# Products of the identity in TensorE's positions without an FFN step

**Profiler page.** One profiled execution on the slowest core, in us unless ns is written; L12 is line 12 of the kernel. 1 busy time (PEld: TensorE's weight loads), 2 busy tenths in 40 slices (PEclk: granted clock), 3 DMA queues, 4 the chain that ended last, 5 costly groups with the idle time before them and its releaser, 6 DMA issues. The chain is left out here.

```text
span 2503.6 us, 34287 instructions
## 1 busy us (share of the span) xinstructions
PE 2025.3 (81%) x10112; PEld 1137.6 (45%) x10112; DVE 1573.0 (63%) x3213; ACT 1356.6 (54%) x2419; POOL 1094.8 (44%) x964
## 2 busy tenths in 40 slices
PE   4678886999899796979869796987969799797990
PEld 3124242555555443545544454544435455455660
DVE  5547575757685774748665584847747485746552
ACT  1365664666566474646647564664746466561110
POOL 1012025202535365263725455352653637637675
PEclk8598897999999898989989898998989899898995
DMA  2756425252627164262716445271643627234663
GB/s 97 182 98 219 84 60 129 73 133 73 187 84 167 48 155 146 90 154 89 188 60 155 109 123 160 94 159 43 159 143 93 149 78 201 83 112 129 195 178 92
DMA packets 229405, 311.23 MB, mean 124 GB/s; under 512 B 28512, under 2 KB 205024, under 8 KB 222320
## 3 DMA queue, kind: packets, MB, share of 16 engines
q1 hardware_dynamic: 143728, 183.18, 28.2%
q0 software_dynamic: 33280, 75.53, 12.1%
q10 hardware_dynamic: 52224, 50.34, 6.2%
HBM read 169.95 MB, written 138.48 MB: 123 GB/s over the span
## 5 line engine op out<-in xcount | busy, mean ns | idle before, releaser
L832 ACT ACTIVATE pt<-S 128x512 f32<-128x512 f32 x1024 | 549.0, 602 | 71.1 <-PE S L1121 62.3
L1097 PE MATMUL S<-ks,qs 96*128 96x512 bf16 x1024 | 327.9, 428 | 287.9 <-DVE mx L1362 223.1
L819 ACT ACTIVATE pt<-S 128x1024 bf16<-128x1024 f32 x384 | 386.5, 1027 | 288.1 <-PE S L1097 277.3
L974 PE MATMUL GU<-w_s,hT 128*128 x1376 | 356.5, 405 | 11.7 <-ACT hT L786 7.9
L1121 PE MATMUL S<-qs,ks 98*128 98x512 bf16 x1024 | 321.9, 384 | 37.3 <-ACT pt L832 22.2
L1377 DVE TENSOR_TENSOR pt<-pt 128x2048 bf16<-128x2048 bf16 (+3 forms) x384 | 327.2, 852 | 9.3
L974 PEld LDWEIGHTS GU<-w_s,hT 128*128 128x128 f32 x1376 | 275.2, 205 | 65.2 <-issue 25.6
L1097 PEld LDWEIGHTS S<-ks,qs 96*128 96x128 bf16 x1024 | 87.7, 103 | 450.1 <-DVE mx L1362 254.3
L647 POOL DMA_INDIRECT hs<-rows,idx x256 | 251.3, 982 | 92.0 <-issue 76.8
L1133 PE MATMUL S<-pt,v_s 128*32 128x512 f32 x2048 | 274.5, 606 | 0.0
L1030 PE MATMUL Y<-w_s,inT 128*128 (+1 forms) x1024 | 264.6, 386 | 8.7 <-ACT inT L793 6.5
(11 more groups left out here) (190 smaller groups left out, 3261.4 us busy)
## 6 DMA issues: line engine op xcount, KB each, us to landing
hin<-hs SPq DMA_DIRECT2D x192, 256.0 KB, 2.9
ys<-yst ACTq DMA_DIRECT2D x192, 256.0 KB, 2.8
part_rows<-parts SPq DMA_DIRECT2D x64, 384.0 KB, 2.7
qs<-part_rows SPq DMA_DIRECT2D x192, 128.0 KB, 5.2
ks<-part_rows SPq DMA_DIRECT2D x192, 128.0 KB, 7.7
hs<-yst SPq DMA_DIRECT2D x8, 1536.0 KB, 13.5
xl<-x SPq DMA_DIRECT2D x16, 512.0 KB, 4.3
xa<-x SPq DMA_DIRECT2D x16, 512.0 KB, 3.8
```

The source lines that it names most:

```text
L819: act.activation(tiles_b[e % 2][:, 2 * j:2 * j + 2, :], S4[:, lo:lo + 2, :], ACT.Copy).then_inc(s_ra, 1)
L832: act.activation(pt[:, g % 2, j, :], S[s % 3], ACT.Exp, scale=SM_SCALE).then_inc(s_ex, 1)
L974: mm = pe.matmul(gate_ups[gate_up_bank(n)][:, t * C:(t + 1) * C], tokens[t][c], w_s[:, bass.ds(weights_at[n][t] + c * C, C)], start=(c == ...
L1097: mm = pe.matmul(banks[j], qs[0:ROWS, h, q * P:(q + 1) * P], ks[0:ROWS, h, :], start=True, stop=True)
```

**Old kernel.**

| | before |
|---|---|
| median of 3 runs | 2508.53 us (2508.17 to 2512.26) |
| the profiled execution: its time, its span | 2505.6 us, 2503.6 us |
| granted TensorE clock, mean | 0.912 |
| TensorE matmuls busy | 2025.3 us (81%) |
| VectorE busy | 1573.0 us (63%) |
| ScalarE busy | 1356.6 us (54%) |
| GpSimd busy | 1094.8 us (44%) |

**Task.**

```python
h = _layernorm(x) * (1 + ca) + sa
x = x + ga * attention(h, qkv_w, qkv_b, proj_w, proj_b)      # softmax over 512 keys, 16 heads
h = _layernorm(x) * (1 + cb) + sb
x = x + gb * ffn(h, gate_kernel, gate_bias, w_gate, w_up, w_down, sw_gate, sw_up, sw_down)

# ffn
topk_idx, topk_weight = _gate(x, gate_kernel, gate_bias)     # 4 of 16 experts
inter = silu(x @ w_gate[e]) * (x @ w_up[e])
y = sum over chosen e of combine[e] * (inter @ w_down[e])
shared = (silu(x @ sw_gate) * (x @ sw_up)) @ sw_down
return y + shared
```

**Change tried.** A new helper issues products of the float32 identity (128x128) with the cosine table (128x512, float32) into the bank `GU`; nothing reads them. Two are issued at the head of every position that has no FFN step and lies ahead of `FIRST_STEP = (3, 3)`, after a wait until VectorE is done with the last step's use of the bank. Twenty-four are issued once, between the first V projection and the first iteration.

```diff
+            def stay_awake(times):
+
+
+                for _ in range(times):
+                    pe.matmul(GU[:, :], ident[:, :], cos_s[:, :], start=True, stop=True)
+
             def iteration(b):
...
                     if step:
                         gate_up(b, e)
+                    elif (b, e) < FIRST_STEP:
+                        n = sum(be < (b, e) for be in ORDER)
+                        if n:
+                            pe.wait_ge(s_fd, 2 * n)
+                        stay_awake(2)
                     if following is not None:
                         columns_of(*position_behind(b, e))
...
             qk(0, 0)
             qk(0, 1)
             v_proj(0)
+            stay_awake(24)
             for b in range(ITERS):
                 iteration(b)
```

**Predicted.** Ahead of the first scatter, the exponential stage's TensorE-ScalarE loop (2.39 us per group) was taken as the bound. Exponential stage +24, tail +3, stalls +5, clock -13 gave +19 us: 2527 us, range 2511 to 2539.

**Outcome.** Change in run time: +1.1%.

The kernel became slower: 2532.78 us (median of 6 runs, 2530.21 to 2540.22) against 2508.35 us before (6 runs beside them, 2500.03 to 2513.42). The ratio is 1.0107 with a 95% interval of 1.0082 to 1.0132, which is 21 to 33 us. The prediction was 2527 us, range 2511 to 2539 us.

The account below looks back on a forecast made before the run.

Parts of the forecast that it names:

- The 24 products fit into the wait for the first stack: Before the first iteration: 24 products and two of the first position need 22 us, fitting the 24.65 us wait.
- The exponential stage: Positions before the first scatter (6 + 6 + 4): two products add about 1.5 of their 1.7 us each, 24 us.
- The maxima stage and the projections: First three iterations: full clock returns 5 us, then 2 to 3 each, 3 at projections; ring stalls cost about 5.
- The projections: At the projections of the first three iterations: the held clock returns 3 us.
- What follows the first scatter is hidden: After the first scatter begins: added time is hidden, as VectorE waits 15.58 us for GpSimd's chain of scatters.
- The strongest rival: Exponential stage: idle gaps take products at some 0.3 us a position; clock returns 13 us or more; about 2500 us; faster 0.09.

**Why the prediction held, and which of its steps did not.**

The measured change is +24.4 us (2532.78 against 2508.35 us), and +19 us was forecast, 2527 us with a range of 2511 to 2539 us. Two terms of the sum were wrong, in opposite directions, so that the time came out this near is luck in good part. The direction and the place of the largest cost were foreseen.

**The main cause.** The products nothing reads take TensorE's time in stages where TensorE sits on a loop with ScalarE or VectorE, and the clock that they hold up does not pay for it. With two products in the positions of the exponential stage alone (8 to 13) the kernel took 1.0050 of the time before, and VectorE knew the slots of the first pair of sequences, the last step ahead of the first scatter, 13.6 us later. (That moment is the mark used below: what follows it only shifts.) With the change as it is but without those positions they were known 10.6 us later, at a ratio of 1.0037. The whole change puts them 22.9 us later. With four products instead of two in the exponential stage each position grew by another 1.71 us, the full length of the two more, so this loop has no room left. The wait for VectorE that stands ahead of the products is not the cause: none of the products has idle time of TensorE ahead of it in the traces.

**The 24 products fit into the wait for the first stack.** Right: 26 products took 22.48 us, and 2.34 us of the wait of 24.65 us remained. Alone, the 24 gave a ratio of 1.0011 (0.9995 to 1.0026).

**The exponential stage was to add 24 us in 16 positions at 1.5 us.** The mechanism was right and the term was mis-sized: with products in these positions alone the loss was 13.6 us. In the inner positions two products lengthen the loop of 2.39 us by 1.30 to 1.40 us, not 1.5. And at the start of the stage in iteration 1 they cost nothing. TensorE stood idle there for 1.68 us, which the forecast had not looked at, and the down products behind that idle time took 3.26 us before and 1.89 us once products filled it. Another 1.7 us came back at the projection of iteration 1, which carried no product: VectorE waited 3.54 us for it instead of 5.24 us.

**The maxima stage and the projections were to return about 13 us by their clock, less 5 us of stalls and 3 us at the tail: 5 us gained.** This step failed, sign and size. Without the products of the exponential stage the same places lost 10.6 us: products in positions 0 to 5 alone lost 9.6 us, those of positions 14 and 15 alone 2.5 us. The 24 alone returned nothing: the slots were known 1.1 us earlier, and 1.0 us of that was there at the first scores, whose DMA had landed earlier. The clock did rise, from 0.50 to 1.00 between 80 and 90 us. But a position of that stage in iteration 2 lasted 5.42 and 6.00 us at half clock without products, and 5.60 and 5.59 us at full clock with two. The shorter scores (a pair in 0.60 instead of 1.03 us) made up for 1.71 us of products and no more, since ScalarE needs 1.02 us a pair at either clock.

Products that met the half clock themselves took 2.7 to 3.6 us. Most of the loss arose at the head of the stage: from the residual to VectorE's first folds in iterations 1 and 2, 10.26 us pass before, and 14.50 and 13.30 us with products everywhere but in positions 8 to 13.

The forecast had counted the gain of a stage that is at full clock of itself, and a stall apart from it. In fact the clock of this stage did not stay up by itself: with the 24 alone it was back at 0.50 within 2 us of the first scores. Even with products it was not sure to: the kernel without those of positions 8 to 13 runs the same program as the whole change up to there, and its clock was 0.74 between 80 and 90 us against 1.00. The Trainium skill puts it so (TensorE: Matmul & The Clock Gate, What's actually happening): "the default state is throttled, and activity releases the throttle." The traces agree in part: the clock was 0.50 from 76 to 90 us before and with the 24 alone, and 1.00 between 80 and 90 us with products in every position, but before TensorE was busy 12.36 of these 14 us and the half clock stayed.

**The projections.** Here the forecast of a gain was right: their wait for VectorE takes the products of position 15 in, and the same work took 3.70 us instead of 5.40. But the products of position 14 lie ahead of the last products with V and cost 1.45 us each time, so little is left: with the products of these two positions alone the residual of iteration 0 came 0.6 us earlier, of which 0.3 us were there ahead of these positions already.

**What follows the first scatter is hidden.** Right: VectorE waited 15.58 us for GpSimd's scatters before and 13.40 us after, and from the slots to the end of that wait it was 43.0 and 43.4 us.

**The strongest rival, that products fit into idle gaps at 0.3 us a position and the clock returns 13 us,** failed in both halves: two products cost 1.30 us a position in the loop, the products in the first wait alone returned nothing, and with those of positions 0 to 7, 14 and 15 added 10.6 us were lost.

The total came out inside the range because the cost of 24 us was put 10 us too high, and the gain of 5 us was in fact a loss of 10.6 us, 16 us worse. These two errors cancel but for 5 us, which is what separates +19 from +24.4 us.

**What to carry to other kernels.**

- In this kernel work that is there only to hold TensorE's clock was free only in a wait that ends on something else: a DMA, another engine's chain. Look for TensorE's idle time in the very position first. The stage with TensorE busy 9 of 10 us, in which ScalarE had only 0.33 us idle, paid 1.30 us for two products of 1.71 us, and the full length for the next two.
- Price the gain as a whole position with the keeping products in it against the position as it is, not as the stage at full clock. Here 5.60 us stood against 5.42 to 6.00 us. A stage that another engine limits to 1.02 us a pair gains little from scores that take 0.60 instead of 1.03 us.
- A higher mean clock (0.912 to 0.930) and a busier TensorE (81 to 83%) say nothing of the time. Take a mark on the path and compare when it comes.

**What the runs showed that was not expected.**

Where the low clock falls depends on small shifts. With products in positions 14 and 15 alone, the exponential stage of iteration 2 begins 0.85 us later than before, with no product near it, and the same eight records of down products take 3.54 instead of 1.89 us; the first normalisation of that stage then comes 2.5 us later. The windows from 350 to 355 us, before and then with those products:

```profile
350.00:355.00 5.00, 4.74 (x29) 1.49 (x28) 3.75 (x13) 4.78 (x10) 2.73 (x2) 1.00 0.31 105
```

```profile
350.00:355.00 5.00, 5.00 (x20) 2.71 (x18) 2.29 (x8) 3.27 (x7) 2.27 (x2) 0.66 0.02 3
```

The granted clock is 1.00 in the one and 0.66 in the other, behind an idle time of TensorE of 1.69 and 1.70 us. The same records took 3.37 us with products in positions 0 to 5 alone and 3.38 us with products everywhere but in positions 8 to 13, so about 1.5 us of the 9.6 and of the 10.6 us lost by those kernels are of this kind.

The same program met a different clock too. Up to position 8 of iteration 0 the whole change and the kernel without the products of positions 8 to 13 are the same, and the trace of the one has 1.00 and that of the other 0.74 between 80 and 90 us; ahead of position 8 they are 4.0 us apart. The Trainium skill (TensorE: Matmul & The Clock Gate, What's actually happening) says that the number of slow matmuls in a warm-up is run-variable. The traces show such a difference where the clock falls; no run here shows it for a warm-up. A ledger of a few us in such a kernel therefore holds some that no single product caused.

The part behind the mark also varies without a change in its work. From the slots of the first pair to the end of the profiled span it was 2124.0 us before, 2126.7 us with the change, 2130.8 us with the 24 alone, 2134.2 us with positions 8 to 13 alone and 2122.4 us with positions 0 to 5 alone. That is 12 us of spread, half the effect that was studied. Executions of one kernel differ as much: 19 of the kernel before lie between 2497.48 and 2517.09 us, and the one profiled with positions 8 to 13 alone was the slowest of its seven. So the ratios carry the total, and the marks, one execution each, the split among positions to within some 4 us. By the ratios positions 8 to 13 alone cost 0.50% (0.30 to 0.70) and all but them 0.37% (0.18 to 0.57), of the 1.07% (0.82 to 1.32) of the whole. What makes the later part vary was not looked into.
